# Two more warming matmuls, and the output stores divided between two DMA queues, in a fused recurrence, expert and projection kernel

**Profiler page.** How to read it: one execution, slowest core, us unless ns; L and a number is a source line. 1 busy time by engine, 2 the same in 40 slices (tenths; PEclk the granted TensorE clock), 3 DMA queues, 4 the chain that set the end, 5 groups by cost and what they waited for, 6 DMA issues and landing times.

```text
span 91.3 us, 1564 instructions
## 1 busy us (share of the span) xinstructions
PE 85.2 (93%) x497; PEld 70.6 (77%) x497; DVE 62.0 (68%) x163; ACT 58.8 (64%) x147; POOL 17.9 (20%) x31
## 2 busy tenths in 40 slices
PE   5999999999999999999999989999999999999900
PEld 1356889979999997898888766788888989999600
DVE  0022739977979799699996887683663848659820
ACT  0513456767677667565748999988988989933000
POOL 5870000000000000000000000099750313870000
PEclk9999999999999999999999999999999999999999
DMA  0584999600000000000000000000000000000221
GB/s 9 156 210 140 234 279 340 180 0 0 0 4 4 0 7 0 0 0 0 0 0 0 0 0 7 0 0 0 0 0 0 4 0 0 0 11 9 81 84 56
DMA packets 6246, 4.14 MB, mean 45 GB/s; under 512 B 515, under 2 KB 5566, under 8 KB 6238
## 3 DMA queue, kind: packets, MB, share of 16 engines
q1 hardware_dynamic: 5862, 3.82, 14.7%
q0 software_dynamic: 192, 0.14, 0.6%
q10 hardware_dynamic: 184, 0.08, 0.3%
HBM read 3.52 MB, written 0.52 MB: 44 GB/s over the span
## 4 chain that ended last, share of the span: by engine, by line
PE 74%; DVE 12%; issue 5%; ACT 3%; DVEq 0%
PE y_ps L668 8%; PE hid_ps L762 6%; PE y_ps L789 6%; PE y_ps L791 5%; PE rnn_ps L739 5%; PE y_ps L790 5%; PE rnn_ps L727 5%; PE hid_ps L763 5%; PE hid_ps L764 5%; PE y_ps L785 5%; PE hid_ps L760 5%; DVE hid_lo L490 4%; PE rnn_ps L716 3%; PE hid_ps L727 2%; DVE hid_hi L486 2%
## 5 line engine op out<-in xcount | busy, mean ns | idle before, releaser
L490 DVE TENSOR_TENSOR hid_lo<-hid_ps,hid_hi 128x512 fp32r<-128x512 f32 (+3 forms) x29 | 17.6, 607 | 9.7 <-ACT hid_hi L340 9.5
L335 ACT ACTIVATE hid_ps<-hid_ps,bias_col 128x512 f32<-128x512 f32 (+3 forms) x29 | 17.2, 594 | 2.5 <-PE hid_ps L764 1.1
L340 ACT ACTIVATE hid_hi<-hid_ps 128x512 fp32r<-128x512 f32 (+3 forms) x29 | 15.5, 533 | 0.9
L789 PE MATMUL y_ps<-hid_hi,dn_hi 128*128 128x512 f32 (+3 forms) x36 | 13.8, 382 | 0.2 <-DVE hid_lo L490 0.2
L762 PE MATMUL hid_ps<-x_hi,up_hi 128*128 128x512 f32 (+3 forms) x36 | 13.5, 375 | 0.0
L763 PE MATMUL hid_ps<-x_lo,up_hi 128*128 128x512 f32 (+3 forms) x36 | 12.9, 359 | 0.0
L764 PE MATMUL hid_ps<-x_hi,up_lo 128*128 128x512 f32 (+3 forms) x36 | 12.9, 359 | 0.0
L791 PE MATMUL y_ps<-hid_lo,dn_hi 128*128 128x512 f32 (+3 forms) x36 | 12.9, 359 | 0.0
L790 PE MATMUL y_ps<-hid_hi,dn_lo 128*128 128x512 f32 (+3 forms) x36 | 12.9, 359 | 0.0
L335 ACT ACTIVATE hid<-hid_ps,bias_col 128x128 f32<-128x128 f32 (+4 forms) x19 | 9.4, 496 | 4.7 <-PE hid_ps L760 2.9
L321 ACT ACTIVATE h<-rnn_ps,cond_col 128x32 f32<-128x32 f32 x24 | 6.8, 285 | 7.8 <-PE rnn_ps L727 7.8
(11 more groups left out here) (142 smaller groups left out, 146.2 us busy)
## 6 DMA issues: line engine op xcount, KB each, us to landing
up_raw<-in_L_cond_ew SPq DMA_DIRECT2D x4, 256.0 KB, 5.9
dn_raw<-in_L_cond_ew SPq DMA_DIRECT2D x4, 256.0 KB, 5.8
out<-o_sb SPq DMA_DIRECT2D x7, 64.0 KB
x_tok<-in_x SPq DMA_DIRECT2D x4, 96.0 KB, 2.9
up_raw<-in_L_cond_sw SPq DMA_DIRECT2D x1, 256.0 KB, 2.8
dn_raw<-in_L_cond_sw SPq DMA_DIRECT2D x1, 256.0 KB, 3.1
x_tok<-in_x SPq DMA_DIRECT2D x2, 64.0 KB
wh_sb<-in_L_cond_Wh SPq DMA_DIRECT2D x2, 64.0 KB, 3.0
```

The lines of the kernel that those rows point to most:

```text
L335: nc.scalar.activation(gelu_out(k, n), hid_ps[k % HPS][:, 0:n], ACT.Gelu_apprx_tanh, bias=bias_col[:, e * NB + j:e * NB + j + 1]).then_inc ...
L340: nc.scalar.activation(hid_hi[:, k % HB, 0:n], gelu_out(k, n), ACT.Identity).then_inc(hid_top_act, 1)
L490: nc.vector.tensor_tensor(hid_lo[:, k % HB, 0:n], gelu_out(k, n), hid_hi[:, k % HB, 0:n].bitcast(f32), ALU.subtract).then_inc(hid_ready, 1)
L789: nc.tensor.matmul(o, dn_hi[:, e, j, :], h_hi, start=j == 0, stop=False)
```

**Timings so far.**

| what | value |
|---|---|
| median of 3 runs | 93.94 us (93.63 to 100.49) |
| the profiled execution's own time | 93.24 us |
| its span in the profile | 91.3 us |
| TensorE busy, share of the span | 85.2 us, 93% |
| VectorE, ScalarE, GpSimd busy | 62.0, 58.8, 17.9 us |
| mean granted clock of TensorE | 0.998 of full speed |

**Task.**

```python
x = x + rnn(x, cond, Wx0, Wh0, b0)          # h = tanh(x_t @ Wx + b + h @ Wh), 32 steps
x = x + rnn(x, cond, Wx1, Wh1, b1)          # a second one over the first's output
w = top2_gate(means of x over tokens, cond) # 4 experts, weights w[b, e]
x = x + sum_e w[:, e] * mask_e * (gelu(x @ ew1[e] + eb1[e]) @ ew2[e] + eb2[e]) \
      + gelu(x @ sw1 + sb1) @ sw2 + sb2     # 128 -> 512 -> 128
ys = cond / sqrt(128); d = rsqrt((ys * ys) @ (w3 * w3) + 1e-8)
x = x + ((x * ys[:, None, :]) @ w3) * d[:, None, :]
```

**Change tried.**

`WARM_STEP` gets two more entries, so one warming matmul more runs in step 16 and one in step 17, behind the recurrence's matmuls and ahead of that step's `up` block. The first six tiles' stores are divided by tile between SyncE and ScalarE. Each of the last two tiles is divided in two halves of 64 partitions, the upper two of its four time steps issued by SyncE, the lower two by ScalarE, each as soon as its tile is summed.

```diff
-WARM_STEP = [2, 2, 1, 1, 0, 1, 1, 1, 1, 1, 1, 0, 1, 0, 1, 0]
+WARM_STEP = [2, 2, 1, 1, 0, 1, 1, 1, 1, 1, 1, 0, 1, 0, 1, 0, 1, 1]
...
             for g, (k0, k1, _, _) in enumerate(GROUPS):
                 sp.wait_ge(last_add, g + 1)
-                for k in range(k0, k1 if g < len(GROUPS) - 1 else k0 + 1):
-                    sp.dma_start(out_tiles[:, :, k, :], o_sb[:, k, :]).then_inc(stored, 16)
-            sp.wait_ge(stored, 16 * TILES)
+                if g < len(GROUPS) - 1:
+                    for k in range(k0, (k0 + k1) // 2):
+                        sp.dma_start(out_tiles[:, :, k, :], o_sb[:, k, :]).then_inc(stored, 16)
+                else:
+                    for i, k in enumerate(range(k0, k1)):
+                        sp.wait_ge(last_add, g + 1 + i)
+                        sp.dma_start(out_tiles[0:TPT // 2, :, k, :], o_sb[0:P // 2, k, :]).then_inc(stored, 16)
+            sp.wait_ge(stored, 16 * (LAST_TILE + 2 * (TILES - LAST_TILE)))
...
-            for i, k in enumerate(range(LAST_TILE + 1, TILES)):
-                act.wait_ge(last_add, len(GROUPS) + 1 + i)
-                act.dma_start(out_tiles[:, :, k, :], o_sb[:, k, :]).then_inc(stored, 16)
+            for g, (k0, k1, _, _) in enumerate(GROUPS[:-1]):
+                act.wait_ge(last_add, g + 1)
+                for k in range((k0 + k1) // 2, k1):
+                    act.dma_start(out_tiles[:, :, k, :], o_sb[:, k, :]).then_inc(stored, 16)
+            for i, k in enumerate(range(LAST_TILE, TILES)):
+                act.wait_ge(last_add, len(GROUPS) + i)
+                act.dma_start(out_tiles[TPT // 2:TPT, :, k, :], o_sb[P // 2:P, k, :]).then_inc(stored, 16)
```

**Outcome.** Change in run time: +1.2%.

The changed kernel took 94.67 us (94.34 to 95.44, six runs); the kernel before, run beside it, took 93.45 to 93.94 us. The ratio is 1.0115, with a 95% interval of 1.0064 to 1.0167: slower by about 1.1 us. Left out of all ratios are executions in a second, slower state: two of the six of the kernel before here, at 100.49 and 106.25 us, and in the experiments eight of its twenty and two of the ten with only the first six stores divided, at 104 to 107 us, while none of the 20 runs of kernels with the two new matmuls and none of the 4 with the halves alone was in it; why is not shown. The profiled execution took 94.34 us, its span 92.4 us against 91.3.

A forecast was written before the change was run, and what follows sets the result against it. The prediction took TensorE to bound the kernel from step 17 to the stores, and the stores' transfer to bound the end. Its sum was 93.94 + 0.2 + 1.5 = 95.6 us, range 94.0 to 96.5.

The forecast's parts named there:

- What sets the end: At the kernel's end, the stores' transfer was to be the limit: an unbroken stream from about 84.2 us at 85 GB/s.
- The first six stores gain nothing from a second queue: Dividing the first six tiles' stores between two queues was to bring nothing; they drain at about 89.0 us.
- The last two tiles, 3.0 us in place of 1.5: Last two tiles' stores: all halves share 2 DMA engines, so 128 KB goes at 43 GB/s, taking 3.0 us, not 1.5.
- The rival: Last stores: halves use different engine pairs, the tail stays or loses up to 0.5 us; 93.6 to 94.1 us, no separate chance.
- Step 17's warming matmul adds its 0.22 us: Behind the recurrence matmul at 20.28, TensorE has no pause, so step 17's new matmul was to add 0.22 us.
- Step 16's matmul: Step 16's new matmul was to land in TensorE's 0.27 us wait for ScalarE's tanh and cost about nothing.
- The term of 0.2 us for the matmul: From step 17 to the stores TensorE stays the limit, so 0.2 us of added matmul time arrives at the end.
- The term of 1.5 us: Added time at the end from the last two tiles' halves: 3.0 us of transfer in place of 1.5.

**Why the prediction was right about the time, and where one step failed.**

The main cause: the last two output tiles were stored in halves whose access pattern has only two time steps outermost. Such a store used two of the sixteen DMA engines, and all four halves the same two, so the last 128 KB left at 43 GB/s in place of 87. That two engines are meant is read from the share of the engines' time, 0.14 where whole stores had 0.29, and from two small closing packets per half where a whole store leaves four. With the halves alone put into the kernel before, it took 95.40 us, 1.6 us more (ratio 1.0175, interval 1.0103 to 1.0246); the whole change cost 1.1 us (ratio 1.0115, interval 1.0064 to 1.0167).

- **What sets the end: right.** The forecast read the end as a transfer queue already full, not as the arithmetic: before, bytes flow at 75 to 87 GB/s from about 84.1 us to 90.6 us. (The forecast gave 87.3 and 87.5 us as the times of the last sum; they are those at which the last two stores were issued, and the last sums began at 86.97.) The changed kernel's last sums began 0.5 us earlier in its profile (a start-up difference of that execution), yet its last bytes came at about 91.7 us.
- **The first six stores gain nothing from a second queue: right.** With only these stores divided, the ratio to before was 0.9974 (0.9929 to 1.0019), and in a stretch with packets of both queues the DMA share was 28.5%, as with one (28.8%). A whole tile has four time steps outermost and gets a quarter of the engines, from either queue.
- **The last two tiles, 3.0 us in place of 1.5: right.** At the end the share read 0.14, with 43 GB/s for both queues together. The whole stream lasted 8.04 us (83.67 to 91.71) where it had lasted 6.47 (84.14 to 90.61), 1.6 us more. The rival, in which each half finds a pair of engines of its own, would have kept 0.29 with both queues flowing at once; they took turns instead, and from 89.5 to 90 us all packets were SyncE's. Nor was it the number or the size of the late stores: with four stores of the same size, two per queue, but 32 sequences outermost, the share rose to 0.71, each of the four left 16 small closing packets (64 in all), and the kernel took 92.50 us, 1.3 us less than before (ratio 0.9865, interval 0.9802 to 0.9928). The Trainium skill ("DMA: Bandwidth & Descriptors", section "Why a DMA increments its semaphore by 16 and not by 1") says that a store's engine count is the largest number up to 16 that divides the outermost sizes of both its sides, and that the lowest-numbered engines are taken. The traces agree: shares of 0.29, 0.14 and up to 0.71 for 4, 2 and 32 rows outermost, with 4, 2 and 16 closing packets per store, and halves of both queues on the same pair; which numbers that pair has, no trace here shows.
- **Step 17's warming matmul adds its 0.22 us: wrong.** The step that failed reads "the chain is TensorE without a pause, so it adds one warming matmul's 0.22 us". Both new matmuls together added 0.01 us where they stand, 3.16 us from the recurrence matmul of step 15 to the down matmul of step 18, against 3.15; with the two matmuls alone the kernel had a ratio of 0.9975 (0.9938 to 1.0011). A chain piece on TensorE can hold more than the matmuls' own streaming. Before, the expert `up` matmul of step 17 and the recurrence matmul behind it stood in the chain with 0.30 and 0.26 us; with the warming matmul ahead of them they took 0.22 and 0.14. The 0.20 us that they lost is nearly all that the new one took (0.22). All three profiles with the new matmul show 0.22 and 0.14, all three without it 0.30 and 0.26. By these rows, what bounds this place is the recurrence's own loop: in both kernels the weight load of the next recurrence matmul starts 0.79 us after the start of the last one, 0.05 us behind ScalarE's tanh. Before, the matmul started with its load and took 0.41 us; after, it started 0.11 us later, when part of the load had run under the other matmuls, and took 0.31. That the new matmul only covers this loading is read from these rows; no run tried it by itself. Step 16's matmul (that step has no `up` block) fell, as forecast, into the wait for the tanh: from the recurrence matmul of step 15 to the end of that of step 17 it is 1.91 us with and without it.
- **The sum.** 95.6 us was forecast; 94.67 was measured. Of the 0.9 us between them, 0.35 is the starting point: the forecast began at 93.94 us, and the runs of the kernel before that enter the ratio had a median of 93.59. The term of 0.2 us for the matmul was 0. The term of 1.5 us was 1.6 in the traces and 1.1 in the ratio of the whole change, whose interval is 0.6 to 1.6 us; the forecast change of 1.7 us lies just outside it. The three parts run alone gave -0.2, -0.2 and +1.6 us, together 1.2; the two small ones both include zero, so whether the rest of the difference is a small gain of theirs or scatter stays open. The profile with the halves alone was 0.9 us longer than that of the whole change (93.3 against 92.4): 0.5 us of it had passed before the last sums, which is the start-up difference, and 0.3 us was in the stream, 8.4 us long there.

**What to carry to other kernels.**

Before a transfer is divided between queues, read the DMA share of the stretch. A share that stays at a quarter, as here, says that few engines work. In these runs the cure was the shape of the pattern (32 rows outermost in place of 4, with a long outermost dimension on the SBUF side too), and not another queue; cutting the outermost dimension to 2 made it worse. Where the chain of waits shows an engine without a gap, compare the same operation's pieces elsewhere in it: one that takes 0.26 us in one place and 0.14 us in another may hold a wait or a weight load, and small work put ahead of it may be free.

**What the runs showed that was not expected.**

The two warming matmuls near 4.7 us took between 0.54 and 0.97 us in six profiles of kernels that are the same up to there. That alone moves the whole recurrence by up to 0.4 us, and with it the span of a single profile. What goes with it is TensorE's clock. The seven warming matmuls at the start took 3.14 to 3.17 us in every profile, some 0.45 us each, where one takes 0.22 us at full clock later: TensorE begins at the lower of its two clock levels (1.2 in place of 2.4 GHz). The first clock record of a trace, at full clock, begins at 4.0 us in the profile of the changed kernel, where the pair took 0.54 us; at 5.2 us with the last stores cut by time step, where it took 0.73; and at 5.6 to 6.4 us in the other four, where it took 0.96 or 0.97. The clock column reads 1.00 ahead of these moments too, but there is no record behind it. Why the clock rose sooner or later in kernels that are the same up to there isn't shown.
